# Rounding dx on GpSimd instead of ScalarE, and making its low part at once, in a scan kernel

### What does this kernel compute?

```python
for i in range(2):
    dt = softplus(y @ Wdt[i] + bdt[i])
    Bm = y @ WB[i] + bB[i]
    Cm = y @ WC[i] + bC[i]
    a = exp(dt[..., None] * A[i])                    # per channel and state
    b = (dt * y)[..., None] * Bm[:, :, None, :]      # dx = dt * y
    h = linear_scan(a, b)                            # h[t] = a[t] * h[t-1] + b[t]
    out = einsum('bldn,bln->bld', h, Cm) + D_skip[i] * y
    y = relu(out) @ Wlin[i] + blin[i]
```

### Which lines change?

ScalarE no longer copies dx to dx_hi in slots 0 to 14 for the next slot (its first one, ahead of slot 0, stays). GpSimd does this copy itself, with the same waits, directly ahead of the subtraction that makes dx_lo; in the loop a one-element operation follows the waits. The place of both is now two groups earlier than dx_lo's was: in most slots after the products of groups 6 and 7 instead of 8 and 9. In slots 0 and 2 it is after groups 8 and 9 instead of 10 and 11, and so it is in slots 1 and 14.

```diff
             def project(o):
                 return dict(wdt=o, z=o + 1, abs=o + 2, wb=o + 3, exp=o + 3, b=o + 3, ln=o + 4, dt=o + 4, wc=o + 5, c=o + 5,
-                            dx=o + 4, dx_hi=o + 11, dx_lo=o + 8)
+                            dx=o + 4, dx_lo=o + 6)
 ...
             if second or before_last:
 
                 at.update(sum2=0, sum3=2, relu=2, lin=3, lin_b=3, diag=3, wdt=4, z=4, abs=5, wb=5, exp=6, b=6, ln=7, dt=6, wc=7,
-                          c=8, dx=7, dx_hi=13, dx_lo=11,
+                          c=8, dx=7, dx_lo=9,
                           tok=9, h=10, cenm=11, cen=11, sq=12, var=13, lnv=14, rstd=15, normal=14,
                           r_trh=0, r_htok=1, r_ln=1, r_rstd=2)
 ...
+            def high_dx(x):
+                pool.wait_ge(dx_done, x + 1)
+                for half in s_in:
+                    pool.wait_ge(half, 32 * x)
+                if not early(x, 2):
+                    pool.wait_ge(b_done, 16 * (x - 1))
+                if not isinstance(x, int):
+                    nc.gpsimd.tensor_tensor(held[:], ident[0:1, 0:1], ident[0:1, 0:1], ALU.mult)
+                nc.gpsimd.tensor_copy(dx_hi[:], dx[:]).then_inc(hi_done, 1)
+
             def low_dx(x):
                 pool.wait_ge(hi_done, x + 1)
                 nc.gpsimd.tensor_tensor(dx_lo[:], dx[:], dx_hi[:].bitcast(f32), ALU.subtract).then_inc(dxlo_done, 1)
 ...
                     if project and at["dx_lo"] in (i, i + 1):
+                        high_dx(project[0])
                         low_dx(project[0])
 ...
                             c_rows(x, 1 - par, l)
-                        if i == at["dx_hi"]:
-                            high_dx(x)
 
             run_slots(act, slot)
```

### What does the profiler show before the change?

The page is one execution under the profiler, slowest core; times in us unless marked ns, Lnnn a source line. Parts: engine busy times, 40 slices in busy tenths (PEclk is TensorE's granted clock), DMA queues, the critical chain, the costliest instruction groups (busy, mean ns, idle before and its releaser), DMA issues. The chain is left out here.

```text
span 740.2 us, 12608 instructions
## 1 busy us (share of the span) xinstructions
PE 536.9 (73%) x2610; PEld 287.6 (39%) x2611; DVE 577.4 (78%) x1148; ACT 404.0 (55%) x816; POOL 493.7 (67%) x424
## 2 busy tenths in 40 slices
PE   5466854987888678687687777658569977999920
PEld 3121221323233223223222322212249966999910
DVE  3188999899999999999999999598835433444438
ACT  3163754766566666576476554545346644666600
POOL 0037667566598789879869958586855566667653
PEclk8575986898877898797799767868779999999975
DMA  8876674865866748568486485448022222222245
GB/s 235 212 192 147 166 180 113 233 155 125 205 148 180 182 119 234 130 169 207 110 218 170 134 213 153 110 109 207 19 47 60 68 70 70 67 63 58 63 147 198
DMA packets 70608, 105.25 MB, mean 142 GB/s; under 512 B 13865, under 2 KB 64910, under 8 KB 70320
## 3 DMA queue, kind: packets, MB, share of 16 engines
q1 hardware_dynamic: 60368, 91.15, 49.1%
q0 software_dynamic: 7584, 9.18, 4.3%
q10 hardware_dynamic: 2624, 4.58, 1.8%
HBM read 81.15 MB, written 15.98 MB: 131 GB/s over the span
## 5 line engine op out<-in xcount | busy, mean ns | idle before, releaser
L459 POOL TENSOR_TENSOR hc_all<-state_all,C 128x996 f32<-128x996 f32 x128 | 272.1, 2127 | 147.1 <-DVE state_all L979 107.0
L979 DVE TENSOR_TENSOR_SCAN state_all<-decay,psum 128x498 f32<-128x498 f32 x256 | 300.6, 1177 | 2.3 <-ACT decay L673 1.9
L673 ACT ACTIVATE decay<-spreadt,acol 128x496 f32<-128x496 f32 x256 | 178.9, 705 | 126.5 <-DMA spreadt<-steps 81.2
L1339 PE MATMUL psum<-S_dx,spreadr 128*128 128x498 f32 x256 | 164.2, 656 | 94.1 <-DVE state_all L979 47.5
L958 DVE TENSOR_TENSOR psum<-psum,B 128x498 f32<-128x498 f32 x256 | 168.6, 663 | 23.9 <-PE psum L1339 23.1
L1339 PEld LDWEIGHTS psum<-S_dx,spreadr 128*128 128x128 f32 x256 | 56.3, 224 | 237.6 <-DVE state_all L979 138.9
L486 POOL DMA_INDIRECT results<-hT,goes_now x70 | 69.4, 992 | 47.1 <-issue 25.8
L1238 PE MATMUL psum<-hc_all,gath 128*32 128x498 f32 x512 | 89.3, 781 | 14.1 <-POOL hc_all L459 13.9
L438 POOL DMA_INDIRECT queue<-staged,seats x64 | 83.1, 1299 | 24.4 <-issue 12.8
L1419 PE MATMUL psum<-moe_all,hc_all 128*128 x560 | 77.9, 283 | 10.2 <-DVE hc_all L1084 9.9
L1093 DVE TENSOR_TENSOR hT<-psum,moe_all 128x128 f32<-128x128 f32 x70 | 20.4, 292 | 79.2 <-DMA results<-hT,goes_now 74.5
(11 more groups left out here) (177 smaller groups left out, 615.7 us busy)
## 6 DMA issues: line engine op xcount, KB each, us to landing
spreadt<-steps SPq DMA_DIRECT2D x256, 249.0 KB, 5.3
xg<-queue SPq DMA_DIRECT2D x70, 64.5 KB, 1.9
steps<-dt SPq DMA_DIRECT2D x16, 249.0 KB, 2.6
S_dx<-dx_lo SPq DMA_DIRECT2D x32, 124.5 KB, 2.3
S_dx<-dx_hi SPq DMA_DIRECT2D x30, 124.5 KB, 2.3
moe_all<-w_down SPq DMA_DIRECT2D x1, 2560.0 KB, 22.2
moe_all<-w_up SPq DMA_DIRECT2D x1, 2064.0 KB, 12.5
moe_all<-results SPq DMA_DIRECT2D x8, 256.0 KB, 6.5
```

Of the source, the lines that this page charges most:

```text
L459: nc.gpsimd.tensor_tensor(hc_all[:, (i % 8) * TOK:(i % 8 + 2) * TOK].rearrange("p (g n) -> p g n", g=2), state_all[:, i % 4:i % 4 + 2, :], ...
L673: nc.scalar.activation(decay[i % 4][:, :, 1:LENGTH], spreadt[i % AHEAD][:, :, 1:LENGTH], ACT.Exp, scale=acol[:, layer, group(i):group(i) + ...
L979: nc.vector.tensor_tensor_scan(state[i % 4], decay[i % 4][:].rearrange("p b t -> p (b t)"), bank(DX + i % 4), 0.0, ALU.mult, ALU.add).then ...
L1339: nc.tensor.matmul(bank(DX + i % 4), spreadr[:, g % 8, :], S_dx[par][:, g // 8, :], start=True, stop=True).then_inc(rep_dx, 1)
```

### How long did it take before?

| | before |
|---|---|
| median of 3 runs | 742.68 us (739.88 to 743.37) |
| profiled execution | 742.0 us, span 740.2 us |
| mean granted TensorE clock | 0.824 |
| VectorE busy | 577.4 us (78%) |
| TensorE busy | 536.9 us (73%) |
| GpSimd busy | 493.7 us (67%) |
| ScalarE busy | 404.0 us (55%) |

### What did the forecast say?

VectorE was taken to set the pace in the recurrent layers, coupled to GpSimd's products by four state buffers. 11 us lost less 6 us given back made +5 us: 747.5 us, range 738 to 756.

### What happened to the run time?

The edit cost 0.72% of the run time.

The kernel took 746.9 us (median of 8 runs, 743.6 to 751.6), against 742.2 us before (8 runs, 739.9 to 743.4): the ratio is 1.0072, 95% interval 1.0042 to 1.0101, about 4.7 us slower. The profiled execution of the changed kernel took 743.6 us, span 741.7 us, which is the fastest of its runs and only 1.5 us above the profiled one of before. Its slots have to be compared one by one, not the spans.

A forecast was written before the change was run, and what follows sets the result against it.

The forecast's parts named there:

- Its frame: Recurrent layers: VectorE sets the pace, busy 29.82 of 30 us; GpSimd has 27.93 us, coupled through four state buffers.
- The products of groups 8 and 9 were to come about 2.3 us later: GpSimd: 1.25 us of dx_lo and about 1.0 us of rounding ahead of these products delay them about 2.3 us.
- The rounding was taken at 1.0 us: GpSimd's added rounding: bounded by 1.25 and 0.60 us, taken as about 1.0 us with semaphore waits and a small op.
- Each slot with layer 1: Slots with scatters up front, four of slots 5 to 13: VectorE loses 2.3 - 0.76 = 1.5 us in each.
- a slack of 0.76 us at scan 12: Products of groups 8 and 9 end 0.76 us before the scan reusing their buffers starts (302.25 + 2.13 against 305.14).
- Each slot with layer 0: Five of slots 5 to 13: products of groups 10 and 11 come 1.0 us later with no slack, costing 1.0 us each.
- The early slots: Four early slots without scatters: the low part lands earlier, TensorE starts the next slot sooner, perhaps 4 us given back.
- The later boundaries: Later slot boundaries: the low part lands earlier and TensorE starts sooner, giving back some 2 us.
- The way named to the other side: Rounding takes only 0.60 us, GpSimd's idle time absorbs most, the boundary gain stands alone: 738 us; chance of faster 0.20.
- the forecast's own gain of 6 us: Slot boundaries: 4 us from the early slots and some 2 us from the later ones, set against 11 us lost.
- 11 us of loss: Slots 5 to 13: 4 x 1.5 + 5 x 1.0 = 11 us lost by VectorE waiting for later products.

### Why was the prediction right, and in which steps it was not?

A slot is one pass of a tile of tokens through one of the two recurrent layers, with 16 groups, each with its scan on VectorE. Of slots 5 to 13 four are with layer 1 and five with layer 0. The low part is dx minus its rounded value; TensorE needs it at the start of the next slot.

The changed kernel is 4.7 us slower (746.9 against 742.2 us). The forecast was 747.5 us, +5 us, in a range of 738 to 756 us that also held a gain. Its frame held: VectorE is busy almost without a break in the scan phase, four state buffers tie a scan to GpSimd's products (of the states with C) four groups back, and the change lengthens GpSimd's work between the products of groups 6, 7 and those of groups 8, 9.

**The main cause.** The low part (1.27 us) and the rounding (0.76 us with the small operation ahead of it, from the end of the products at 326.67 to the start of the low part at 327.43) now stand ahead of the products of groups 8 and 9. These start 2.0 us later behind the scans that feed them, and scan 12, which reuses the buffer of group 8, has to wait for them. From scan 10 to scan 12 it took 3.72 us with layer 1 and 3.33 us with layer 0, now 5.1 and 4.35 us, so about 1.4 and 1.0 us are lost in most of these slots. In the stretch from 200 to 440 us VectorE's scans idled 7.8 us for GpSimd's products, against 0.2 us before. With the change made only from slot 5 on, where GpSimd also issues indirect DMAs (scatters), the kernel took 750.6 us, 8.5 us more than before (742.1 us in the runs beside it).

**Against it stands a gain**, which the forecast put at 4 us for the early slots. With the change made only in slots 0 to 4 the kernel took 738.4 us, 3.7 us less than before. There GpSimd has no scatters and time to spare, and the low part lands earlier: at the first boundary TensorE's wait for it falls from 4.86 to 2.24 us and VectorE's idle time from 2.3 to 0.3 us. The sum, 8.5 - 3.7 = 4.8 us, is the measured change; each of the two is known to some 3 us only.

**Place or amount?** Both count, each through another scan. With only the low part moved, and the rounding left on ScalarE, GpSimd has no more work than before and the kernel is still 3.8 us slower (745.9 us). Its step from scan 10 to scan 12 is 4.3 us with layer 1, 0.6 us above that of before. So a loss does not need the rounding on GpSimd. It is not all of one kind, though: some 2 us of it, in the one trace, come from a slot in which GpSimd stood 2.1 us for ScalarE's rounding. With both operations on GpSimd, but after the products of groups 8 and 9, scan 12 doesn't wait at all, yet the kernel is 7.0 us slower (749.1 us). About 3.3 us of that lie in slots 5 to 13, where later scans wait for products, and 3.4 us in slots 0 to 4 and 14, where the low part ends 0.7 to 1.0 us later at most boundaries and TensorE waits longer for it (6.10 us at the first, 4.86 before). The early place is what makes slots 5 to 13 10 us longer in the traces instead of 3 us, and also what gives slots 0 to 4 their gain.

Step by step:

- The products of groups 8 and 9 were to come about 2.3 us later: right in kind, 2.0 us measured. The rounding was taken at 1.0 us with its waits and a small operation; it is 0.59 us of work, and 0.76 us pass with the small operation. The Trainium skill, GPSIMD Engine Reference, section Engine selection, says that a one-input elementwise operation there is roughly at line rate and a two-input one about half as fast as on VectorE. The trace agrees: the subtraction took 1.27 us on GpSimd and 0.68 us where VectorE makes it once, ahead of slot 0, while the copy took 0.59 us on GpSimd and 0.60 us on ScalarE.
- Each slot with layer 1, whose scatters stand in its first groups, was to lose 1.5 us, the 2.3 us less a slack of 0.76 us at scan 12: 1.4 us measured.
- Each slot with layer 0 was to lose 1.0 us, as the products of groups 10 and 11 come later and have no slack. The size was right, the scan wrong, so the match of the size is luck. Scan 14 was expected to wait. In the trace scan 12 waits 0.93 us, for groups 8 and 9. The forecast had not put the 2 us against the slack of scan 12 in this slot, which was about 1.16 us: 2.04 less 1.16, with 0.13 us from the end of the products to the start of a scan that waits, gives 1.0 us. Once scan 12 has waited, scan 14 comes late enough not to wait again (it starts 0.48 us after its products' end, with 0.29 us before).
- The early slots were to give back 4 us, from one boundary at which VectorE had waited 2.3 us. 3.7 us were measured, but not step by step as forecast. VectorE's idle time at the first three boundaries (2.3, 1.2 and 2.0 us) is gone but for 0.3 us, and it had none at the next two. Slot 1, though, is 0.7 us longer: near its start VectorE waits 2.06 us for TensorE, whose granted clock is 0.51 there and was 1.00 before (two matmuls took 1.95 instead of 1.10 us). With the change in slots 0 to 4 alone, slot 1 is 1.7 us longer, at a granted clock of 0.50 in 68 to 74 us.
- The later boundaries were to give 2 us back: missed. The steps from scan 10 to scan 12 grew by 9.3 us in sum over slots 5 to 13, and these slots are 10.3 us longer in the trace, so nothing came back. TensorE's wait for the low part did vanish in 200 to 440 us (20.1 us before, none reported after), and ScalarE's wait for the spread step times fell from 34.7 to 2.9 us, but VectorE had not been waiting behind them there: its own idle time for TensorE in that stretch was 2.6 us before and 4.1 us after.
- The way named to the other side was that the rounding takes only 0.60 us and is absorbed, for 738 us (the forecast's own gain of 6 us makes that 736.7). The rounding is that short, but nothing is absorbed, since the 1.27 us of low part ahead of the same products is by itself beyond the slack of 0.73 us with layer 1 (from the end of the products to the start of scan 12).

The total came out near in part by errors that offset each other: 11 us of loss were forecast over slots 5 to 13 where the traces show 9 to 10 us in the steps of scan 12, and 2 us of gain at the later boundaries where there is none. From slot 5 on that made a forecast of 9 us; measured are 8.5 us by the medians and 10 us in one trace, the slowest execution of its kernel. These two figures are not reconciled further; the interval of the first is +5.4 to +10.9 us.

### What carries over to other kernels?

Where a producer and a consumer share a few buffers, a helper that moves to an earlier place is paid with the slack of the next buffer release behind it. Read that slack for every kind of slot (end of the release to start of the instruction that reuses the buffer), and put the whole push against each release in order, the nearest first. A wait that disappears on an engine that is not the bottleneck (here 20 us of TensorE) is no gain. When a loop has stretches with and without slack, make the change only where the slack is: here the change in slots 0 to 4 alone took 738.4 us, faster than either kernel (742.1 us before in the runs beside it, 746.9 us changed).

### What did the runs show of the hardware?

- On GpSimd a copy of 128x498 f32 to f32r took 0.59 us and a two-operand subtraction of the same size 1.27 us; ScalarE took 0.60 us for the copy. I had allowed up to twice that for the copy.
- The profiled executions differ by some us already at the start, though the six kernels have the same program up to there. The first step-time operation of VectorE began at 24.5 us in the profiled execution of the changed kernel and at 29.4 us in that of before. In the other four it began at 25.3 to 30.6 us. TensorE's matmul of the later rows had waited for their load, 7.94 us in the first and 12.60 us in the second:

```profile
21.88 2.03 PE L1176 MATMUL psum<-rows,wtok 64*128 64x498 f32 x2 [7.94 <-DMA rows<-x_rows]
```

```profile
26.75 2.02 PE L1167 MATMUL psum<-rows,wtok 64*128 64x498 f32 x2 [12.60 <-DMA rows<-x_rows]
```

This is as large as the effect studied. It is why the spans of two single traces (1.5 us apart) understate the change, and why slots were compared. What decides when the load lands was not tried.
